# Low parts of the spline weights and of the low-rank factors: VectorE's subtractions moved to GpSimd

## The diff under test

The subtraction of the low part of the low-rank factors for the next pair moves from VectorE to GpSimd; it stays in the second slot (c == 1), there behind the normalisation of the probabilities and ahead of the subtraction for the spline coefficients. Only the first pair's factors, ahead of the loop, stay on VectorE. The three subtractions of the spline weights' low parts move from the end of VectorE's third slot (c == 2) to the end of GpSimd's fourth (c == 3).

```diff
@@ VectorE
-            def lora_low(e):
-                wait_for(dve, lb_hi_ready, e + 1)
+            def first_lora_low():
+                wait_for(dve, lb_hi_ready, 1)
                 low(lb[32:64, :], lb_raw[32:64, :], lb[32:64, :]).then_inc(lb_ready, 1)
...
-            def low_spline(p, w):
-                wait_for(dve, fw_hi_ready, 3 * p + w + 1)
-                dst, src = weight_views(w, p, 1)
-                low(dst, src, weight_views(w, p, 0)[0]).then_inc(fw_ready, 1)
...
-                    if c == 1:
-                        lora_low(p + 1)
...
-                if active and c == 2:
-                    for w in range(3):
-                        low_spline(p, w)
...
-            lora_low(0)
+            first_lora_low()
@@ GpSimd
+            def lora_low(e, s):
+                wait_for(pool, lb_hi_ready, e + 1)
+
+                wait_for(pool, prob_ready, s)
+                gp.tensor_tensor(lb[32:64, :], lb_raw[32:64, :], lb[32:64, :].bitcast(F32), ALU.subtract
+                                 ).then_inc(lb_ready, 1)
+                wait_for(pool, lb_ready, e + 1)
+
+            def low_spline(p, w):
+                wait_for(pool, fw_hi_ready, 3 * p + w + 1)
+                dst, src = weight_views(w, p, 1)
+                gp.tensor_tensor(dst, src, weight_views(w, p, 0)[0].bitcast(F32), ALU.subtract).then_inc(fw_ready, 1)
...
                 if active and c == 1:
+                    lora_low(p + 1, s)
                     wait_for(pool, coef_hi_ready, p + 1)
...
                 if active and c == 2:
                     low_weights(4 * p + 3, 1, flat3(wo[1][:, :, :]), flat3(wo[0][:, :, :]))
+                if active and c == 3:
+                    for w in range(3):
+                        low_spline(p, w)
```

## The program it belongs to

```python
def reference(x, ctx, ...):
    x = layernorm(x + attn(x))                 # attn adds its own residual: x + x + out
    x = layernorm(x + wkv(time_decay, time_first, k=x, v=ctx))   # a scan over the tokens
    return layernorm(x + ffn(x))

def attn(x):                                   # 16 heads of 128, window 64
    h = rmsnorm(x) * norm_w
    q, k, v = (h @ W.T + h @ A.T @ B.T / 16 for each of q, k, v)   # low-rank factors A, B of rank 16
    q, k = rope(q), rope(k)
    out = softmax(q @ k.T / sqrt(128) + mask) @ v
    return x + out @ wo.T + out @ oA.T @ oB.T / 16

def ffn(x):                                    # 256 -> 1024 -> 256
    gate_w, up_w, down_w = (spline_reconstruct(c) for c in (gate_cp, up_cp, down_cp))
    return (silu(x @ gate_w.T) * (x @ up_w.T)) @ down_w.T
```

## Baseline

| | |
|---|---|
| time, median of 3 runs | 455.55 us (454.38 to 456.19) |
| span of the profiled execution | 451.3 us |
| TensorE matmul busy | 372.2 us, 82% of the span |
| VectorE busy | 380.1 us, 84% |
| ScalarE busy | 260.4 us, 58% |
| GpSimd busy | 245.6 us, 54% |

### Profiler output for the unedited kernel

How to read it: one execution, slowest core, us unless ns; L and a number is a source line. 1 busy time by engine, 2 the same in 40 slices (tenths; PEclk the granted TensorE clock), 3 DMA queues, 4 the chain that set the end, 5 groups by cost and what they waited for, 6 DMA issues and landing times. The chain is left out here.

```text
span 451.3 us, 7985 instructions
## 1 busy us (share of the span) xinstructions
PE 372.2 (82%) x2384; PEld 333.3 (74%) x2384; DVE 380.1 (84%) x588; ACT 260.4 (58%) x637; POOL 245.6 (54%) x202
## 2 busy tenths in 40 slices
PE   0786999989989989998998997999720298969993
PEld 0574999969979878997997987898620286858883
DVE  1679899979989996998997899999799999985534
ACT  4565777667858756766884875678243075212220
POOL 2365667547647645754763764585235429941422
PEclk9998999989999999999998999999985578998998
DMA  8711121102201201210210120000000000000101
GB/s 239 217 70 54 36 71 54 37 0 96 61 0 70 76 12 39 83 35 0 96 61 0 70 68 19 1 1 1 1 0 0 0 1 1 0 1 0 48 0 47
DMA packets 9794, 18.81 MB, mean 42 GB/s; under 512 B 1648, under 2 KB 5616, under 8 KB 9776
## 3 DMA queue, kind: packets, MB, share of 16 engines
q1 hardware_dynamic: 9344, 18.00, 12.8%
q10 hardware_dynamic: 432, 0.59, 0.4%
HBM read 17.53 MB, written 1.05 MB: 41 GB/s over the span
## 5 line engine op out<-in xcount | busy, mean ns | idle before, releaser
L1271 POOL TENSOR_TENSOR turned<-turned,cst 128x512 f32<-128x512 f32 x64 | 85.5, 1351 | 18.2 <-ACT turned L625 17.7
L645 ACT ACTIVATE prob<-prob,neg_max 128x128 f32<-128x128 f32 x128 | 49.8, 391 | 38.4 <-DVE neg_max L935 38.4
L1281 POOL TENSOR_TENSOR prob<-prob,row_inv 128x512 f32<-128x512 f32 x32 | 33.3, 1042 | 66.7 <-DVE row_inv L942 66.7
L337 PE MATMUL ring<-xt_hi,wqk_hi 128*128 128x512 f32 x128 | 55.7, 435 | 15.5 <-DVE v_now L908 13.3
L871 DVE TENSOR_TENSOR straight<-ring,cst 128x512 f32<-128x512 f32 x64 | 43.7, 682 | 16.1 <-ACT turned L625 16.1
L338 PE MATMUL ring<-xt_lo,wqk_hi 128*128 128x512 f32 x128 | 53.0, 414 | 0.0
L339 PE MATMUL ring<-xt_hi,wqk_lo 128*128 128x512 f32 x128 | 52.6, 411 | 0.0
L624 ACT ACTIVATE turned<-ring 64x512 f32<-64x512 f32 x64 | 38.1, 595 | 14.1 <-PE ring L339 12.3
L337 PEld LDWEIGHTS ring<-xt_hi,wqk_hi 128*128 128x128 f32 x128 | 25.6, 200 | 22.0 <-DVE v_now L908 12.0
L337 PE MATMUL wo_bank<-wo_hi,ot_hi 128*128 128x256 f32 x128 | 38.8, 303 | 3.3 <-DVE ot_lo L864 3.3
L625 ACT ACTIVATE turned<-ring 64x512 f32<-64x512 f32 x64 | 37.8, 590 | 0.7
(11 more groups left out here) (170 smaller groups left out, 1156.6 us busy)
## 6 DMA issues: line engine op xcount, KB each, us to landing
w_raw<-in_w_qkv_dram SPq DMA_DIRECT2D x8, 768.0 KB, 4.1
lb_raw<-in_lora_b_dram SPq DMA_DIRECT2D x27, 96.0 KB, 2.1
wo_raw<-in_w_o_dram SPq DMA_DIRECT2D x8, 256.0 KB, 2.6
spline_tab<-in_spline_dram SPq DMA_DIRECT2D x24, 64.0 KB, 1.8
x_raw<-in_x_dram SPq DMA_DIRECT2D x2, 512.0 KB, 7.1
second<-in_piece_dram SPq DMA_DIRECT2D x8, 128.0 KB, 2.1
v_t<-in_ctx_t_dram SPq DMA_DIRECT2D x1, 1024.0 KB, 11.9
knot_rows<-in_knots_dram SPq DMA_DIRECT2D x8, 96.0 KB, 1.9
```

The lines of the kernel that those rows point to most:

```text
L337: pe.matmul(dst, lh, rh, start=first, stop=False, skip_group_check=True)
L645: ins = copy(prob[par][:, b, :], prob[par][:, b, :], ACT.Exp, bias=neg_max[:, b:b + 1], scale=1.0, accum_out=row_sum[:, b:b + 1])
L1271: gp.tensor_tensor(turned[m][:, :, :], turned[m][:, :, :], rope_sin[m].unsqueeze(1).to_broadcast([P, GB, T]), ALU.mult).then_inc(turned_re ...
L1281: gp.tensor_tensor(prob[par][:, :, :], prob[par][:, :, :], row_inv[:, :].unsqueeze(2).to_broadcast([P, GB, T]), ALU.mult).then_inc(prob_re ...
```

## Expected

The prediction took TensorE's wait for VectorE's late copy of the last values as the bound. Removing 13.3 us of it and 2 in the first pair, with 3 back, gave 12 us less: 443.5 us, range 437 to 453.

## Measured

New time over old: 0.9628, so faster.

The kernel with the change takes 437.5 us (median of four runs, 437.1 to 438.4) against 455.52 us before, a ratio of 0.9628 with a 95% interval of 0.9606 to 0.9651: 18.0 us less. The profiled execution has a span of 436.1 us against 451.3.

What follows compares the result with a forecast made beforehand.

Steps and rivals of the forecast that it cites:

- The sum: Over the eight head pairs: 13.3 us of TensorE waits and 2 in the first pair go, 3 come back, 12 us less.
- the low-rank subtraction: In each pair: one of four subtractions, 6.5 us together, that make VectorE late; its 2.13 us leave VectorE.
- What bounds the stage: In the head pairs: TensorE waits for VectorE's late copy of the last values, 2.2 us each, 13.3 us over 6 waits.
- products with the sines: In GpSimd's second slot: they start about 1 us later, while VectorE arrives 2 us earlier and only waits.
- The prices on GpSimd: In each pair: 0.65 us for each of three spline subtractions and 1.9 for the low-rank one, 3.9 us.
- What comes back: On TensorE in the pairs: 3 us return as new short waits for GpSimd.
- The first pair: TensorE's single 3.8 us wait there for the low-rank factors shrinks by 2 us.
- The strongest other way: GpSimd's sines come late in every pair, VectorE stalls, 12 us added over seven pairs, 467 us; slower had chance 0.06.

## Afterwards

### Why the prediction was right, and where it was too small

The forecast was 443.5 us, a drop of 12; measured were 437.5 us, a drop of 18.0, half a microsecond above the low end of the range (437). The sum had no term for TensorE's clock and a gain for the low-rank subtraction that did not come, so that the range held is in part luck.

**What bounds the stage: right.** The prediction said that TensorE idles 2.2 us at the end of each pair of the loop because VectorE copies the last values out too late. That is the main cause of the gain. With the change no such wait is left (13.3 us over six before), and with the spline subtractions alone moved to GpSimd the kernel took 435.39 us against 454.82, with TensorE busy through every pair of 34.36 us. With these subtractions kept on VectorE, but behind that copy, the waits for it were gone too and the loop took 216.62 us instead of 226.01: it is their place ahead of the copy, not VectorE's load, that made this wait. The load still showed, in a wait of 1.07 us a pair for another VectorE instruction and in 5.6 us that came back outside the loop, so that this kernel took 450.15 us. The wait costs slightly more than its 2.2 us: a pair before that kept its full clock took 36.83 us, 2.47 more than 34.36, so 14.8 us in six pairs.

**The term that was missed: the clock behind the wait.** The sum counted TensorE's idle time and nothing behind it. In the trace before, TensorE ran at half clock (granted 0.50, 1.2 GHz) for about 3.4 us after it had stood idle in three of the six waits, and those pairs took 38.4 to 38.7 us instead of 36.8: 1.84, 1.57 and 1.55 us, 5.0 in all. With eight matmuls put into each wait, and VectorE as late as before, five pairs took 36.8 to 36.9 us and the first 37.1, all at full clock, and the kernel 449.57 us instead of 454.82. Why three of six equal waits were followed by a low clock and three were not was not tried. The Trainium skill, "TensorE: Matmul & The Clock Gate", section "What's actually happening", says that the array's clock is set by how busy TensorE has lately been, 1.2 GHz when idle and 2.4 when busy; the filled wait agrees, with 1.00 in all six pairs. The two terms, 14.8 and 5.0, are the 19.8 us that the loop gains with the spline subtractions alone (206.18 us against 226.01).

**The low-rank subtraction: wrong.** The prediction made VectorE late by four subtractions, 6.5 us a pair. Only the three of the spline weights count. With the low-rank one alone moved, the wait for the last values was still six times 2.2 us and the kernel took 453.5 us against 454.82: in the place of the 2.0 us VectorE waited 1.7 us for ScalarE and TensorE, and one of its additions behind took 0.7 us longer. On GpSimd it even costs a little. That its products with the sines (for the rotation of q and k) start later was predicted, but not put into the sum: one of VectorE's additions beside them takes 1.4 us instead of 0.68, and TensorE waits 0.3 to 0.4 us for a bank in each pair. The loop takes 208.68 us with the whole change and 206.18 with the spline part alone, 2.5 more.

**The prices on GpSimd: near.** Estimated were 0.65 us for a spline subtraction and 1.9 for the low-rank one; they took 0.81 and 1.84. They fell into GpSimd's idle time for the most part; it waits 42.8 us for VectorE's reciprocals instead of 66.7.

**What comes back: the size near, the place not.** The prediction gave 3 us back as short waits for GpSimd. The new wait in the loop is for VectorE, 1.7 us in all. Another 1.7 comes back in the last pair. Ahead of it VectorE makes the tables of the scan. It begins them 4.1 us ahead of that pair's first low-rank matmuls in both kernels, but they take 4.8 us now instead of 3.5 (the two passes over them 3.07 instead of 2.01), so they ended 0.6 us ahead of these matmuls before the change (286.6 and 287.2 us) and 0.7 us behind them after it (271.0 and 270.3). One of TensorE's waits for VectorE in that pair grew from 0.94 to 1.57 us, and an idle time of 0.41, for which the profile names no other engine, is new; both stand also with the spline subtractions alone moved. A third grew from 0.20 to 0.82, and that one goes with the low-rank subtraction: it is 0.82 with that alone moved, and 0.20 with the spline ones alone. Why the tables take longer was not tried.

**The first pair: wrong.** Two of the 3.8 us that TensorE waits there for the low-rank factors were to come back. The wait fell by 1.7 us (1.3 and 0.8 are left), but the loop still begins 0.4 us later, after a longer stretch at a low clock (granted 0.66 instead of 0.83 between 40 and 50 us) and a start that was 0.8 us later before anything that the change touches. The longer stretch is not the work of the shorter wait: in the three runs that left that wait at 3.8 us (the spline subtractions alone moved, or put a slot later on VectorE, or the loop's waits filled with matmuls) the clock was 0.66 to 0.70 there as well. What made it longer stays open. With the spline subtractions alone moved, where the wait stayed, the first pair took 0.7 us longer than with the whole change, 39.0 against 38.3, and that is what the shorter wait was worth.

The sum in the traces: 14.8 and 5.0 less in the loop and 2.5 back for the low-rank subtraction, so 17.3 us; 0.4 and 1.7 back outside it; 15.2 in all. That the times differ by 18.0 fits the choice of executions: the profiled one of before, 451.3 us, was one of its shorter ones (in 14 further runs the span was 450.9 to 453.9 us, in 12 of them 451.8 to 453.5), and the profiled one of after the longest of four (436.1 us, the others 434.8 to 435.3).

**The strongest other way did not happen.** It had GpSimd's products with the sines late in every pair and VectorE stalled by them, 467 us. They were late in the second slot, but what VectorE lost by it there was 0.7 us in one addition, after it had been spared 2.0 us.

### What to carry to other kernels

Ask of each instruction on a busy engine whether time taken there reaches the wait that ends last. Here VectorE was 84% busy, and the 4.3 us a pair that stood in the slot before the late copy gave the whole gain, while 2 us another slot earlier gave none in the loop. When a short idle time of TensorE goes away, look in the rows behind it whether the matmuls that follow run at half clock, and add that stretch to the sum.

### What the runs showed of the hardware

Three spline subtractions on VectorE took 4.27 us in the loop but 1.29 us in the last pair. In the timelines of the kernel before, GpSimd is at work beside the three of the loop, and idle through the first 0.7 us of the three of the last pair:

```profile
158.82 1.28 POOL L1277 TENSOR_TENSOR wqk_lo<-w_sum,wqk_hi 128x512 fp32r<-128x512 f32 x1 [1.51 <-ACT wqk_hi L630]
159.14 4.27 DVE L864 TENSOR_TENSOR fw_lo<-made,fw_hi 128x256 f32 x3
160.06 2.92 POOL L1271 TENSOR_TENSOR turned<-turned,cst 128x512 f32<-128x512 f32 x2
```

```profile
310.19 1.29 DVE L864 TENSOR_TENSOR fw_lo<-made,fw_hi 128x256 fp32r<-128x256 f32 x3
310.93 2.91 POOL L1271 TENSOR_TENSOR turned<-turned,cst 128x512 f32<-128x512 f32 x2 [1.94 <-ACT turned L625]
```

The rows differ in the type written as well, f32 and fp32r. That is not what makes the difference: with these subtractions on VectorE one slot later, three with fp32r in the first pair were slow too, beside a busy GpSimd:

```profile
58.71 3.42 DVE L864 TENSOR_TENSOR fw_lo<-made,fw_hi 128x256 fp32r<-128x256 f32 x3
```

```profile
58.67 1.29 POOL L1277 TENSOR_TENSOR wqk_lo<-w_sum,wqk_hi 128x512 fp32r<-128x512 f32 x1 [2.73 <-ACT wqk_hi L630]
60.24 2.99 POOL L1271 TENSOR_TENSOR turned<-turned,cst 128x512 f32<-128x512 f32 x2 [0.28 <-ACT turned L625]
```

So of the 4.3 us taken off VectorE ahead of the late copy, an estimated 3 (4.27 less 1.29) were time that it lost beside GpSimd's instructions, and GpSimd does the same three in 2.4 us. The Trainium skill, "SBUF — State Buffer", section "Who interferes with whom", says that a VectorE instruction with two inputs in SBUF contends with a GpSimd instruction that reads SBUF; these rows agree, but no run here took GpSimd's instructions away to show it. VectorE's products with the cosines (L871), with one input in PSUM, took 0.66 to 0.69 us in all 64 places, beside GpSimd or not.
